# Earlier row copies, and three pack copies on ScalarE, in a two-layer graph kernel

## What was changed

A row tile is kept in step +7, behind that step's maxima and column evacuation and ahead of its third job and its `pack`, where it was kept at the start of step +8. For the next head's first half, `pack_first` makes the three second copies on ScalarE in step 3, between the high part and the row tile's exponential; GpSimd made them in step 2. The second half's stay on GpSimd in step 4. VectorE's own copies of the second half move from the end of step 4 to the end of step 5. The semaphore counts follow.

```diff
@@
 ROW_TILES = 8
 STREAMED_ROWS = (2, 5, 7)
 FIRST_COLS = 5
-TO_EXP, TO_HI, TO_LOW, TO_TURN_HI, TO_TURN_LO, TO_WEIGH, TO_KEEP = 1, 2, 3, 3, 4, 7, 8
+TO_EXP, TO_HI, TO_LOW, TO_TURN_HI, TO_TURN_LO, TO_WEIGH, TO_KEEP = 1, 2, 3, 3, 4, 7, 7
 OUT_STEP = 16
 STREAMS = 3
 OUT_ORDER = (8, 9, 10, 11, 0, 1, 2, 3, 12, 13, 14, 15, 4, 5, 6, 7)
@@
         def qA(p): return packs[:, p, 2, :]
         def qB(p): return packs[:, p, 3, :]
 
-        def half_done(h, i): return 4 + 6 * (h - 1) + 3 * i if h >= 1 else 2 * i
+        def half_done(h): return 4 + 3 * (h - 1) if h >= 1 else 0
 
 
         def prob(s): return work[:, 1024 * (s % 2):1024 * (s % 2) + 1024]
@@
         aux_done = sem("aux_done")
         packs_ready = sem("packs_ready")
         packs_half = sem("packs_half")
+        packs_first = sem("packs_first")
         c_ready = sem("c_ready")
         scores_ready = sem("scores_ready")
         exp_done = sem("exp_done")
@@
                 pool.wait_ge(aux_done, job("proj", h, i) + 1)
                 if h >= 1:
                     pool.wait_ge(lo_pool, lo_count(ST * (h - 1) + 2 + 2 * i))
-                if i == 0 and h > 1:
-                    pool.wait_ge(scores_ready, (h - 1) * ST)
-                done = half_done(h, i)
+                done = half_done(h) if h >= 1 else 2 * i
                 g_.tensor_copy(qB(par)[0:64, cols], split_hi[0:64, :]).then_inc(packs_half, 1)
                 pool.wait_ge(packs_half, done + 1)
                 g_.tensor_copy(kB(par)[0:64, cols], split_lo[64:128, :]).then_inc(packs_half, 1)
@@
                     if s < ST and pool_step(s):
                         pool.wait_ge(hi_done, n + 1)
                         g_.tensor_tensor(prob_lo(n), prob(s), prob_hi(n), ALU.subtract).then_inc(lo_pool, 1)
-                    if h < H - 1 and s in (2, 4):
-                        pack_second(h + 1, s // 2 - 1)
+                    if h < H - 1 and s == 4:
+                        pack_second(h + 1, 1)
                     for k in splits_at(s) if h == H - 1 else ():
                         pool.wait_ge(o_hi_ready, k + 1)
                         g_.tensor_tensor(o_parts(k)[:, HK:2 * HK], kept(k), o_parts(k)[:, 0:HK],
@@
                 a.activation(g_split[:, n * TB:(n + 1) * TB, 0, :],
                              g_f(n).rearrange("p (t d) -> p t d", d=D), ACT.Copy).then_inc(g_hi, 1)
 
+            def pack_first(h):
+
+                par = h % 2
+                act.wait_ge(aux_done, job("proj", h, 0) + 1)
+                if h == 1:
+                    masks_stored(act)
+                    act.wait_ge(maskT_filled, 2 * NCT)
+                else:
+                    act.wait_ge(scores_ready, (h - 1) * ST)
+                a.activation(qB(par)[0:64, 0:HALF], split_hi[0:64, :], ACT.Copy).then_inc(packs_first, 1)
+                a.activation(kB(par)[0:64, 0:HALF], split_lo[64:128, :], ACT.Copy).then_inc(packs_first, 1)
+                a.activation(qA(par)[64:128, 0:HALF], split_lo[0:64, :], ACT.Copy).then_inc(packs_first, 1)
+
             for h in range(H):
                 for s in range(ST if h < H - 1 else LAST_STEPS):
                     n = h * ST + s
@@
                             act.wait_ge(pv_done, n - LAG_BUFS + 1)
                         act.wait_ge(exp_done, n + 1)
                         a.activation(prob_hi(n), prob(s), ACT.Copy).then_inc(hi_done, 1)
+                    if s == 3 and h < H - 1:
+                        pack_first(h + 1)
                     for r in rows_at(n, TO_EXP):
                         row_probabilities(r)
                     for r in rows_at(n, TO_HI):
@@
                     v.tensor_copy(qA(par)[64:128, cols], split_lo[0:64, :]).then_inc(packs_ready, 1)
                     dve.wait_ge(packs_ready, 2 * h + i + 1)
 
-            PACK_AT = {1: (0, False), 4: (1, False)}
+            PACK_AT = {1: (0, False), 5: (1, False)}
 
             def drain(kind, h, i):
 
@@
                 if kind == "proj":
                     if h >= 1 or i > 0:
                         dve.wait_ge(packs_ready, 2 * h + i)
-                        dve.wait_ge(packs_half, half_done(h, i))
+                        if i == 0:
+                            dve.wait_ge(packs_half, half_done(h))
+                        elif h >= 1:
+                            dve.wait_ge(packs_first, 3 * h)
+                        else:
+                            dve.wait_ge(packs_half, 2)
                     link(v.tensor_scalar(split_hi[:, :], aux_flat(n), 1.0 / WS, None, ALU.mult))
                     settle()
                     v.scalar_tensor_tensor(out=split_lo[:, :], in0=aux_flat(n), scalar=1.0 / WS,
@@
                 for s in range(LAST_STEPS if last else ST):
                     n = ST * h + s
                     jobs = JOBS_AT[n] if s < ST else []
-                    for r in rows_at(n, TO_KEEP):
-                        keep_row(r)
                     for one in jobs[0:1]:
                         drain(*one)
                     if 1 <= s <= ST and not pool_step(s - 1):
@@
                     if s == LAG - 1 and h >= 1:
                         dve.wait_ge(pv_done, h * ST)
                         evacuate(h - 1, NCB - 1)
+                    for r in rows_at(n, TO_KEEP):
+                        keep_row(r)
                     for k in splits_at(s) if last else ():
                         split_heads(k)
                     if last and out_index(s - 1) is not None:
@@
                     if i == 0:
                         pe.wait_ge(packs_ready, 2 * h + 2)
                         if h >= 1:
-                            pe.wait_ge(packs_half, half_done(h + 1, 0))
+                            pe.wait_ge(packs_half, half_done(h + 1))
+                            pe.wait_ge(packs_first, 3 * h)
                     q = (NR + i // 2) * P
                     for c in range(2):
                         k0 = i % 2 * HALF + c * QB
@@
                 elif kind == "row":
                     if i == 0:
                         pe.wait_ge(packs_ready, 2 * h + 2)
-                        pe.wait_ge(packs_half, half_done(h + 1, 0))
+                        pe.wait_ge(packs_half, half_done(h + 1))
+                        if h >= 1:
+                            pe.wait_ge(packs_first, 3 * h)
                         if h == 1:
                             pe.wait_ge(ones_set, 2)
                     q = i // 2 * P
@@
                 b, pair = s // MP, s % MP
                 n, par = ST * h + s, h % 2
                 if n == 0 and a == 0:
-                    pe.wait_ge(packs_half, half_done(1, 0))
+                    pe.wait_ge(packs_half, half_done(1))
                 if pair == 0 and a == 0:
                     pe.wait_ge(aux_done, job("crow", h, b) + 1)
                 if a == 0 and n >= 1:
```

## The computation

```python
h = jnp.maximum(_layernorm(x), 0.0)
# attention over the graph, 8 heads, key dimension 64
adj1 = jnp.maximum(adj, eye)
q = einsum('nd,hdk->hnk', h, Wqs); k = einsum('nd,hdk->hnk', h, Wks); v = einsum('nd,hdk->hnk', h, Wvs)
scores = einsum('hqk,hmk->hqm', q, k) * kd ** (-0.5)
scores = scores + 0.01 * eye - 1e16 * (1.0 - adj1)
x = x + einsum('hqm,hmk,hko->qo', softmax(scores), v, Wo)
# second layer
h = jnp.maximum(_layernorm(x), 0.0)
dis = (adj.sum(axis=1) + 1e-8) ** (-0.5)
x = x + ((dis[:, None] * adj * dis[None, :]) @ h) @ W.T + b
```

## The kernel as it stood

| | before |
|---|---|
| time, median of 3 (lowest to highest) | 845.22 us (842.62 to 846.93) |
| the profiled execution's own time | 841.5 us |
| its span | 839.8 us |
| mean granted TensorE clock | 0.961 |
| PE busy | 734.7 us (87%) |
| DVE busy | 651.5 us (78%) |
| ACT busy | 593.6 us (71%) |
| POOL busy | 509.1 us (61%) |
| chain that ended last: PE, DVE, POOL, issue, DMA, ACT | 59, 15, 9, 6, 5, 4% |

### One profiled run, no edit

How to read it: one execution, slowest core, us unless ns; L and a number is a source line. 1 busy time by engine, 2 the same in 40 slices (tenths; PEclk the granted TensorE clock), 3 DMA queues, 4 the chain that set the end, 5 groups by cost and what they waited for, 6 DMA issues and landing times.

```text
span 839.8 us, 22584 instructions
## 1 busy us (share of the span) xinstructions
PE 734.7 (87%) x9486; PEld 471.8 (56%) x9572; DVE 651.5 (78%) x1212; ACT 593.6 (71%) x558; POOL 509.1 (61%) x275
## 2 busy tenths in 40 slices
PE   2568889988988999899989998999899988589898
PEld 2334456555655665566547655665566655566455
DVE  7897888888788888878887879887887877565702
ACT  5876678777876887678767976886788988444310
POOL 1101776678568766866687668667867878833200
PEclk9768999999999999999999999999999999899999
DMA  9997679999987899789979996998899999882002
GB/s 282 389 425 284 174 176 189 197 158 180 197 189 169 163 204 198 157 161 205 203 152 188 192 200 153 179 210 177 167 212 224 210 233 218 189 152 50 1 26 76
DMA packets 332197, 157.59 MB, mean 188 GB/s; under 512 B 308288, under 2 KB 317376, under 8 KB 330048
## 3 DMA queue, kind: packets, MB, share of 16 engines
q1 hardware_dynamic: 332096, 156.14, 85.4%
HBM read 70.65 MB, written 14.16 MB: 101 GB/s over the span
## 4 chain that ended last, share of the span: by engine, by line
PE 59%; DVE 15%; POOL 9%; issue 6%; DMA 5%; ACT 4%; SPq 2%; DVEq 0%; POOLq 0%; ACTq 0%
PE aux_ps L1163 5%; PE aux_ps L1144 5%; POOL work L555 5%; PE aux_ps L1174 5%; DMA work<-work 4%; DVE work L888 4%; PE scores_ps L1247 4%; PE scores_ps L1248 4%; PE aux_ps L1178 4%; PE aux_ps L1316 3%; PE acc_ps L1216 3%; PE acc_ps L1214 3%; PE acc_ps L1215 3%; PE scores_ps L1249 3%; PE acc_ps L1270 2%
## 5 line engine op out<-in xcount | busy, mean ns | idle before, releaser
L555 POOL TENSOR_TENSOR work<-work 128x1024 f16<-128x1024 f32 x128 | 272.0, 2145 | 30.6 <-DMA work<-work 28.9
L592 POOL TENSOR_TENSOR work<-work 128x1024 f16<-128x1024 f32 x64 | 154.4, 2412 | 134.8 <-ACT work L712 134.7
L708 ACT ACTIVATE work<-scores_ps 128x1024 f32<-128x1024 f32 x128 | 130.5, 1020 | 124.3 <-PE scores_ps L1249 113.2
L871 DVE CUSTOM_DVE_ANT_0 aux_ps<-aux_ps,masks 128x1024 f32<-128x1024 f32 x120 | 147.0, 1232 | 53.3 <-PE aux_ps L1163 52.9
L888 DVE CUSTOM_DVE_ANT_0 work<-aux_ps,masks 128x1024 f32<-128x1024 f32 x128 | 156.0, 1219 | 20.5 <-POOL work L555 12.1
L712 ACT ACTIVATE work<-work 128x1024 f16<-128x1024 f32 x128 | 135.3, 1057 | 11.6
L1270 PE MATMUL acc_ps<-values,work 128*128 128x65 f16 x1024 | 122.6, 195 | 14.3 <-DVE head_out L911 7.4
L636 ACT ACTIVATE work<-work,row_shift 128x2048 f32<-128x2048 f32 x64 | 127.2, 1987 | 0.0
L1274 PE MATMUL acc_ps<-values,work 128*128 128x65 f16 x1024 | 122.9, 197 | 0.0
L1272 PE MATMUL acc_ps<-values,work 128*128 128x64 f16 x1024 | 122.3, 194 | 0.0
L1270 PEld LDWEIGHTS acc_ps<-values,work 128*128 128x128 f16 x1024 | 98.4, 100 | 41.4 <-issue 13.6
(11 more groups left out here) (168 smaller groups left out, 1438.1 us busy)
## 6 DMA issues: line engine op xcount, KB each, us to landing
masks<-mask_rows SPq DMA_DIRECT2D x83, 512.0 KB, 4.3
work<-in_adj_dram SPq DMA_DIRECT2D x16, 1024.0 KB, 8.6
mask_rows<-packs SPq DMA_DIRECT2D x8, 512.0 KB, 6.8
mask_rows<-masks SPq DMA_DIRECT2D x8, 512.0 KB, 5.8
heads_kept<-head_out SPq DMA_DIRECT2D x28, 128.0 KB, 4.2
work<-work SPq DMA_TRANSPOSE x192, 4.3
work<-in_x_dram SPq DMA_DIRECT2D x4, 512.0 KB, 5.4
packs<-in_x_dram SPq DMA_DIRECT2D x4, 512.0 KB, 4.5
```

The source lines that it names most:

```text
L555: g_.tensor_tensor(row_lo_sb[:, cols], row_prob(r)[:, cols], row_hi_sb(r)[:, cols], ALU.subtract).then_inc(row_lo, 1)
L592: g_.tensor_tensor(prob_lo(n), prob(s), prob_hi(n), ALU.subtract).then_inc(lo_pool, 1)
L871: v.tensor_tensor_reduce(out=aux_flat(n), in0=aux_flat(n), in1=rows[:, half * HALF:(half + 1) * HALF], scale=1.0, scalar=-3e38, op0=ALU.ad ...
```

## Forecast, written ahead of the run

TensorE was taken to lead the chain of waits in the steady heads, broken about twice per head where VectorE is late. 845.2 - 7.4 - 1.6 - 3.5 + 2.1 = 834.8, so 835 us, range 829 to 842.

## Measured

New time over old: 1.0271, so slower.

| | before | after |
|---|---|---|
| time, median of 4 (lowest to highest) | 844.55 us (842.62 to 846.93) | 867.75 us (864.98 to 869.69) |
| ratio after to before | | 1.0271, 95% interval 1.0229 to 1.0313 |
| span of the profiled execution | 839.8 us | 867.4 us |
| mean granted TensorE clock | 0.961 | 0.943 |
| PE busy | 734.7 us | 746.1 us |

A forecast was written before the change was run, and what follows sets the result against it.

The forecast's parts named there:

- The wait for the row copy behind step 1's pack copies: Step 1, the weighing that opens a column block: TensorE's wait for the row copy should go, 7.4 us gained.
- the 1.6 us of the last head: Last head: row copies move ahead of the mask restoring; half of the 3.2 us wait there counted as gained, 1.6 us.
- The three ScalarE copies: Before step 4's exponential: about 1.06 us each, just fitting 3.29 us of idle; 0.3 us charged in 7 heads, 2.1 us.
- the second break: Steps 4 to 6: TensorE waits 17.5 us for a maximum's drain behind pack copies; only 3.5 us counted as gained.
- The term of -3.5 us: Steps 4 to 6: gain from less engine overlap and the keep's earlier place, about 0.5 us in each of 7 heads.
- The way to the other side: ScalarE copies cost over 1.06 us, delaying drain and exponential 2 us in 7 heads: 852 us; slower by over 0.5%: 0.05.

## Review

### Why the prediction was wrong

**The main cause, shown.** The kernel became 23.2 us slower because VectorE's three copies of the second half of nodes moved from the end of step 4 to the end of step 5. In step 4 they met GpSimd's short copies and took 3.3 us. In step 5 they meet GpSimd's 2.1 to 2.3 us low parts, take 5.0 us in five of seven heads, and stand directly ahead of the row drain of step 6, for which TensorE then waits 30.3 us in 8 waits. Moved alone, they make the kernel before 3.3% slower (872.58 us). Put back alone, they turn the changed kernel from 2.7% slower to 0.7% faster (839.34 us). With GpSimd's low part of step 5 cut to 16 columns and the copies left in step 5, they take 1.3 us and the loss is gone (823.29 us, with some of GpSimd's own work gone too).

**How the copy gets its length.** A VectorE copy that meets a GpSimd instruction does not run slower in proportion to its columns, it waits for that instruction's end. 0.42 us alone became 1.17 us beside GpSimd copies of 1.05 to 1.13 us, and 2.26 us beside low parts of 2.2 us. A copy of only 16 columns still took 2.01 us and ended 0.04 us behind the low part that it met. In the changed kernel every copy of full width that took over 0.6 us ended 0.2 to 0.3 us behind the end of a GpSimd instruction. The Trainium skill, "SBUF — State Buffer", section "SBUF: two separate sides", states this for a VectorE copy in one of its two-port modes: the port pair that it shares with GpSimd is an exclusive lock and not a bandwidth split, held for the whole instruction, and the engine that comes second is blocked until it ends. The traces agree in every head; in which mode these copies ran, no view here shows.

**The second half of the loss is TensorE's clock, by the traces.** Of the 4.1 us lost per head, 2.0 us lie behind the wait. In one head read in detail the granted clock fell to 0.50, its lower level of 1.2 GHz, while TensorE stood still for 4.23 us, and it was still there after a second pause of 1.87 us: the next 4 us hold 43 matmuls, where the full clock gave 81 in the kernel with the narrow low part. Over five heads the clock was at 0.50 for 10 us before the change and for 44 us after it, in every one of the five. With VectorE's copies cut to 16 columns VectorE's copy of the maxima row at the end of step 6 came 16.9 us behind the projection's drain in four of the five heads, earlier than the 17.4 us of before the change, and 21.0 us in the fifth. The kernel still took 854.23 us: the clock was at 0.50 for 27 us, and the piece behind took 39.1 us against 37.2. No run changes the clock alone, so the share of it is read from these pieces and not measured by itself.

**Step by step.**

- The wait for the row copy behind step 1's pack copies, 7.4 us, was expected to go. Right: it went. With the 1.6 us of the last head 9.0 us were counted for the early row copy, and alone it gave a ratio of 0.9894, which is 9.0 us of 846.95. That the two agree so closely is in part luck: the interval reaches from 5 to 13 us, TensorE's idle time at the weighing of a column block fell by 5.8 us (14.3 to 8.5) and not by 7.4, and in the last head the wait of 3.2 us became one of 2.6 us for a DMA.
- The three ScalarE copies were priced at 1.06 us each and 2.1 us of loss in all. The price was right (1.04 to 1.05 us). The drain of the second half's projection did wait for them, 1.86 us in one head, but the net cost was small. In the changed kernel with the pack in step 4 the drain came 9.7 us behind the first half's pack, against 9.2 us with the row copy alone, and the next piece, up to the copy of the maxima row, was shorter by as much (17.0 against 17.5 us). That kernel has a ratio of 0.9927, the early row copy alone 0.9894. Their difference, 0.33% or 2.8 us, is small beside their intervals, which overlap.
- The failed step is the one on the second break. It said that with the pack copies behind the maxima "only less overlap of the two engines and the keep's earlier place are left", a gain of 0.5 us per head and 3.5 us in all. It took the copies' length as falling and their new place as free. They met longer GpSimd instructions, so the overlap grew: 3.3 us became 5.0, and the piece from the projection's drain to step 6's maxima row went from 17.4 to 19.8 us. The term of -3.5 us was in truth about +28 us (1.0328 on 846.95 us with that move alone), with the clock's share in it.
- The way to the other side that was named, ScalarE copies that are late by 2 us per head and give 852 us, is not the one that happened. The trace of the kernel before had the rows that warn of what did happen: VectorE's pack copy lasted 0.42 us at 330 us, with GpSimd idle, and 0.92 to 1.17 us at 348 us, about the length of the GpSimd copy beside it. The next GpSimd instructions were the pair of low parts at 351.75 us, 2.11 us each, beside which the moved copies would come to stand.

The sum that the ratios give: early row copy -9, ScalarE copies +3, pack copies in step 5 +28, together +22 us, against 23.2 us measured.

### What to carry to other kernels

When a VectorE copy in SBUF is moved, look up which GpSimd instructions run at its new place and price each copy at what is left of the instruction that it will meet, and not at its own length. Narrower copies help only in part: with 16 columns in place of 1,024 the kernel took 854.23 us against 867.75. A place just ahead of a drain that TensorE waits for was the dear one here, since TensorE's wait of about 4 us there went with several more at the lower clock. Parts of a change that share no resource should be priced and tried one by one: here one part was worth -1.1% and another +3.3%.

### What the runs showed of the hardware

- A VectorE copy of 16 columns took 2.01 to 2.11 us when it met a GpSimd low part, and 0.17 us when it met none.
- GpSimd's side of it is smaller: a pair of low parts took 4.46 us beside VectorE's copies against 4.22 us, and the column block's low part of step 4, begun beside VectorE's own low part, took 2.67 us in the kernel before, where others that met no such work took 2.13 to 2.14 us.
- TensorE's clock was at 0.50 for 27 us of five heads even where its waits for the row drain were down to 17.3 us in 8 waits (10 us before the change). In one such head it fell within a microsecond of the end of a pause of 1.75 us, and a pause of 2.07 us came behind it. Before the change, pauses of 2.70 and 2.15 us that ended 6.1 us apart were followed by a mean clock of 0.58 over 4 us in one head.
- ScalarE's copies of 64 x 1024 fp16 within SBUF took 1.04 to 1.06 us, with a GpSimd low part running beside them (it began at 346.85 us).
